# A graph network kernel: node rows spread over the edges are kept column by column in the two message stages

## The diff under test

The tile `own` is declared as [128, 25, fills] instead of [128, fills, 25]: column after column, with the values of one column side by side. The scans write it, the outer product and `finish3` read it, and the first row is put into it, with the indices exchanged accordingly. In a scan's output a step from one column to the next is now `fills` words instead of one word. For the outer product the features of one edge now lie side by side instead of 25 words apart. The other tiles, the number of instructions and their order on every engine stay as they are.

```
-                own = [sb(f"{name}_own{b}", [P, fills, CW], F32, ctx) for b in range(2)]
+                own = [sb(f"{name}_own{b}", [P, CW, fills], F32, ctx) for b in range(2)]
...
-                    start.link(dve.tensor_copy(own[1][:, :, CW - 1], first_row[:, 0:fills]))
+                    start.link(dve.tensor_copy(own[1][:, CW - 1, :], first_row[:, 0:fills]))
...
-                            last = dve.tensor_tensor_scan(own[b][:, f, :], kp, ex[b][:, :, f], own[1 - b][:, f, CW - 1:CW],
+                            last = dve.tensor_tensor_scan(own[b][:, :, f], kp, ex[b][:, :, f], own[1 - b][:, CW - 1, f:f + 1],
                                                           ALU.mult, ALU.add)
...
-                        mine = own[b][:, 0:D, :].rearrange("p f t -> p t f")
+                        mine = own[b][:, :, 0:D]
...
-                return dve.tensor_tensor(msg[:, :, :], prod, own[:, D:2 * D, :].rearrange("p f t -> p t f"), ALU.add)
+                return dve.tensor_tensor(msg[:, :, :], prod, own[:, :, D:2 * D], ALU.add)
```

## The program it belongs to

```
# layer 2 (row = edge_index[0], col = edge_index[1])
x_j = node_features[col]
m = jnp.einsum('ei,ej,ijh->eh', x_j, edge_attr_e3nn, W_msg_tp) * norm_msg_tp     # 16 x 8 -> 16
m = jax.nn.silu(m)
agg = jax.ops.segment_sum(m @ W_msg_lin * norm_lin, row, num_segments=n_nodes)
# layer 4
edge_mats = (edge_features @ kernel + bias).reshape(-1, d, d)                    # 16 -> 16 x 16
neighbors = node_features[pair_indices[:, 1]]
transformed = jnp.einsum('eij,ej->ei', edge_mats, neighbors)
aggregated = jax.ops.segment_sum(transformed, pair_indices[:, 0], num_segments=...)
```

## Where the time went without the edit

| | us |
|---|---|
| median of 3 timed runs | 28349.22 |
| lowest and highest of them | 28346.67, 28424.53 |
| span of the profiled execution | 34032.4 |
| VectorE busy in the span | 17082.3 (50%) |
| POOL busy in the span | 19447.1 (57%) |
| PE busy in the span | 16860.3 (50%) |
| window of msg1 in the span | about 13217 to 17180 |
| window of msg3 in the span | about 27843 to 33627 |

### Its profile

The page is one execution under the profiler, slowest core; times in us unless marked ns, Lnnn a source line. Parts: engine busy times, 40 slices in busy tenths (PEclk is TensorE's granted clock), DMA queues, the critical chain, the costliest instruction groups (busy, mean ns, idle before and its releaser), DMA issues. The chain is left out here.

```text
span 34032.4 us, 315667 instructions
## 1 busy us (share of the span) xinstructions
PE 16860.3 (50%) x98808; PEld 12028.2 (35%) x98808; DVE 17082.3 (50%) x40576; ACT 3681.0 (11%) x7157; POOL 19447.1 (57%) x17570
## 2 busy tenths in 40 slices
PE   4100000244444435777744666666666627666663
PEld 3100000133333333555532333333333325555552
DVE  9355555155555543555533444444444536555654
ACT  0000000111111111111100111111111001111110
POOL 0677777655555554666625555555555555555554
PEclk6555555555555556888856777777777757777776
DMA  3011111011111110000010000000000110000001
GB/s 125 19 27 27 27 27 27 15 21 21 21 21 20 20 19 13 22 22 22 21 53 14 13 14 14 14 14 14 14 14 14 27 42 17 17 18 18 17 17 58
DMA packets 1032557, 815.73 MB, mean 24 GB/s; under 512 B 602134, under 2 KB 922910, under 8 KB 1028512
## 3 DMA queue, kind: packets, MB, share of 16 engines
q0 software_dynamic: 561792, 189.30, 5.0%
q1 hardware_dynamic: 366264, 291.81, 3.3%
q10 hardware_dynamic: 104400, 333.49, 2.5%
HBM read 416.39 MB, written 396.80 MB: 24 GB/s over the span
## 5 line engine op out<-in xcount | busy, mean ns | idle before, releaser
L864 POOL DMA_INDIRECT gat_got<-table,gat_idx x6250 | 7051.8, 1128 | 3590.9 <-issue 2742.8
L1335 POOL DMA_INDIRECT msgs<-msg_msg,msg_pos x4875 | 6040.2, 1239 | 3732.2 <-DVE msg_msg L2055 1716.9
L1245 PE MATMUL sheaf_dps<-sheaf_dhotq,sheaf_dleft 128*128 128x392 bf16 x18000 | 3743.5, 353 | 2039.7 <-issue 2038.6
L1245 PE MATMUL msg_dps<-msg_dhotq,msg_dleft 128*128 128x392 bf16 x16500 | 3613.5, 372 | 354.9 <-issue 353.7
L1553 POOL DMA_INDIRECT msgs<-sheaf_msg,sheaf_pos x1625 | 1759.8, 1083 | 3362.5 <-issue 3362.5
L1545 POOL DMA_INDIRECT sheaf_got<-table,sheaf_idx x3125 | 2967.5, 950 | 953.0 <-issue 952.0
L1159 PE MATMUL place_look_ps<-place_nexts,place_hot_at 98*128 98x128 f32 x5000 | 1659.9, 473 | 3073.7 <-ACT place_nexts L1101 1741.3
L1245 PEld LDWEIGHTS sheaf_dps<-sheaf_dhotq,sheaf_dleft 128*128 128x128 bf16 x18000 | 1821.4, 102 | 3707.7 <-issue 2736.9
L327 PE MATMUL hist_s_counts<-hist_s_hot_k,hist_s_hot_a 128*98 128x128 bf16 x3125 | 362.8, 314 | 4362.2 <-DVE hist_s_hot_k L281 4362.2
L1159 PEld LDWEIGHTS place_look_ps<-place_nexts,place_hot_at 98*128 98x128 f32 x5000 | 1320.8, 324 | 3322.3 <-issue 2329.0
L1600 DVE TENSOR_TENSOR sheaf_v<-sheaf_vps,b_pair 128x800 f32<-128x800 f32 x125 | 124.0, 992 | 4586.7 <-PE sheaf_vps L1660 4542.2
(11 more groups left out here) (459 smaller groups left out, 27121.6 us busy)
## 6 DMA issues: line engine op xcount, KB each, us to landing
gat_got<-table,gat_idx POOLq DMA_INDIRECT x6250
msg_ex<-ex SPq DMA_DIRECT2D x250, 400.0 KB
gat_sums<-gat_acc ACTq DMA_DIRECT2D x125, 675.0 KB
msgs<-msg_msg,msg_pos POOLq DMA_INDIRECT x4875
tail_m<-msgs SPq DMA_DIRECT2D x75, 800.0 KB
src_sums<-tail_acc ACTq DMA_DIRECT2D x75, 800.0 KB
gat_sums<-gat_acc ACTq DMA_DIRECT2D x125, 425.0 KB
ex<-zeros ACTq DMA_DIRECT2D x25, 2000.0 KB
```

The source lines that it names most:

```text
L864: pool.indirect_dma_start(got[b][:, j, :], None, table, bass.IndirectOffsetOnAxis(idx[b][:, j:j + 1], 0)).then_inc(gathered[b], 16)
L1245: last = pe.matmul(self.acc[:, n, 0:self.BQ], left[:, s_, t, :], hot_q[:, t, n * self.BQ:(n + 1) * self.BQ], start=False, stop=False, skip ...
L1335: pool.indirect_dma_start(msgs, bass.IndirectOffsetOnAxis(pos[b][:, j:j + 1], 0), msg[b][:, j, :], None).then_inc(scattered[b], 16)
```

## Measured

Change in run time: -3.1%.

The changed kernel takes 27478.07 us (median of 4 runs, 27472.28 to 27483.6), the kernel before 28350.85 us in the same comparison. The ratio is 0.969, with a 95% interval of 0.9676 to 0.9704: 873 us less. 27550 was forecast, in a range from 27430 to 28130.

What follows compares the result with a forecast made beforehand. POOL's scatters were taken to bound msg3: its turn falls from 39.8 to 33.4 us, 6.4 us over 125 turns, 800 us, all else zero. 28349 - 800 = 27550, range 27430 to 28130.

Steps and rivals of the forecast that it cites:

- What bounds msg3: Second message stage: POOL's 20 scatters set the turn, 38.9 us by rate, 39.8 traced; a third is VectorE's outer product.
- the stalls: PE and VectorE standing for "issue" in the profiled execution, taken as its 5683 us excess and absent or few in timed runs.
- the rival with stalls in the timed runs: PE stays late in both turns of msg3; gain only 0 to 420 us, 27,930 to 28,349; chance 0.12.
- the lost break: In msg3 a shorter outer product leaves scatter backlog less pause, so short turns stall too: +490 us, 28,840; chance 0.05.
- The outer product of msg3: VectorE instruction over 6400 elements falls from 13607 ns to 6.83 us, 6.78 less per turn, its features now side by side.
- The outer product of msg1 and the scans: First message stage's outer product, already 1.09 ns per element, and the 6000 scans, now writing with a step: zero change.
- msg_msg: VectorE operation of msg3 between PE's last product and the scatters: 0.40 us less per turn, hidden behind POOL's queue.
- Where the time goes: POOL's msg3 turn falls from 39.8 to 33.4 us, 6.4 us over 125 turns: 800 us; other stages zero.
- The hold: One POOL scatter per msg3 turn, 14.41 us instead of 0.97 beside the outer product, shrinks with that instruction to about 7.6.
- the 0.4 us per turn that I gave back: Deducted from msg3's gain because POOL at 33.0 us would be only 0.9 us ahead of PE at 32.1.
- POOL quicker without the profiler: Recording slows POOL, so PE binds msg3 after the change: gain 275 to 540 us, 27,810 to 28,075; PE-binding case 0.18.
- The profiled execution: Whole kernel under the profiler: shorter outer product mostly covered by late PE, 0 to 420 us gained, span 33,600 to 34,030.

Runs made afterwards that it cites:

- finish_only: Kernel before, with only the 16 bias values that msg_msg of msg3 reads kept column by column: 28374.37 us, ratio 0.9988.
- split_run: Changed kernel, with the outer product of msg3 formed in five pieces of 5 columns, nothing waited for between them: 26918.76 us, ratio 0.9498.
- outer_only: Kernel before, with only the 16 features that the outer product of msg3 reads kept column by column: 27564.1 us, ratio 0.9704.

## Looking back

### Why the prediction was right, point by point

- **What bounds msg3.** Right. POOL sets the turn, at 38.8 us in the undisturbed profile where I had 38.9 by rate and 39.8 as traced. That the stalls were not in the timed runs was right too, and the rival with stalls in the timed runs falls with them, as does the lost break that depended on it. Both were given 0.17 together; a second profile of the same kernel would have settled them. The waits for PE and for msg_msg and the alternating turns that I read first came from that disturbed execution; POOL's stretch 30008 to 30048, which the sum rests on, was close to an undisturbed turn.
- **The outer product of msg3.** 6829 ns forecast, 6826 measured. The scaling from the two rows of msg1 held to 3 ns. That it is so exact is luck in part: the 574 ns are those of another operation, which reads PSUM.
- **The outer product of msg1 and the scans.** Nothing forecast; 3493 as before, and 260 ns against 257. The 36 ns per scan that came out of the Trainium skill's figure for an output with a step ("Vector Engine (DVE) Microarchitecture Reference", § 5.2) do not show; why not was not tried.
- **msg_msg.** 0.40 us forecast, 0.40 measured (973 to 570), earning nothing. That was wrong in size: some 35 us by finish_only (9 to 60).
- **Where the time goes.** The hold fell from 13.8 or 14.0 to 7.3 or 6.9 us and the turn by 6.9 us; 6.8 less for the hold was forecast, 6.4 with what I gave back. Both turns of the sum were too long, 39.8 against 38.8 measured and 33.4 against 31.9. The term that was mis-sized is the 0.4 us per turn that I gave back because PE, at 32.1 us, seemed only 0.9 us behind POOL. That figure held a stretch at the lower clock: PE needs 27.4 us when it is kept busy (split_run, clock 0.97), 4.5 us less than POOL's 31.9, and no loss to it shows. outer_only measures the term: 840 us where the sum had 800. These 40 us and the 35 us of msg_msg cover the 72 us between 27550 and 27478.
- **POOL quicker without the profiler.** Falls: the profiled execution of the changed kernel took 27473.26 us and the three others 27472.28 to 27483.6, so recording cost no time that shows. PE at 32.1 us would also have left a turn longer than the 31.9 us measured.
- **The profiled execution.** I expected 33,600 to 34,030 us for its span, and a fall of less than half that of the timed median. It was 27471.5. The step that failed is that the next profile would be disturbed like the first. So the sign that I had named for it, a profiled span that falls by less than half of what the timed median falls, did not come, although the stalls did belong to one profiled execution.

### What to carry to other kernels

Where indirect DMAs of POOL set the pace, look for scatters of several times the usual length, and lay VectorE's timeline beside them: an instruction with two SBUF inputs costs its whole length there, even if VectorE itself has time to spare. Make such instructions short, by an operand that is read side by side, or cut them into pieces about as long as one scatter; here the pieces brought nearly as much again as the layout. And if a profiled execution is much longer than the timed runs, profile again before reading waits from it.

### What the runs showed of the hardware

- An operand read innermost with a step of 25 words costs VectorE about 1 ns more per element: 13607 ns for 6400 elements against 6826 side by side (1.06 each), 973 against 570 ns for 400 (1.01). If the same operand is repeated innermost eight times, the step costs nothing (3493 ns for 3200 in both layouts).
- A scan of 25 columns costs the same whether it writes side by side or with a step of 64 or 128 bytes (257 and 260 ns).
- An indirect DMA of POOL is held by an outer product with two SBUF inputs until 0.83 to 0.85 us after its end, and not at all by a reduction of 6.82 us with one. With 800 values written in 0.99 us it is held by an instruction with two inputs in SBUF (1.74 us) and not by one with one in SBUF and one in PSUM (0.97).
- Between two such VectorE instructions without a gap POOL may get in (1.10 us per scatter beside five pieces in 7.10 us) or may be held over five of them (14.29 us beside five in 13.83 us).
- One profiled execution can be 20% longer than the timed runs, with PE and VectorE stalled between instructions; another of the same kernel was as long as they are.
